# A spectral filter kernel: sums spread over the periods, and the masked products moved from VectorE to GpSimd

## The edit

`parts_before` gives the parts other slots: forward groups one slot later, backward groups two slots later, with one slot left without parts before the backward transform. The strip sums are ordered by `strips_of` and `strips_at`, at most one a period, between the second and third slot; the squares have one buffer instead of two. `root` stands between those slots too and takes 12 steps instead of 14. ScalarE takes the magnitude in a step of its own after the MLP's work of the slot; magnitudes have two buffers and o2 has three. VectorE makes the maximum and compares it with the threshold; GpSimd multiplies o2 by that mask. `fold` is in two halves, two slots apart, and reloads are issued at other periods. On TensorE the second mixing matmul of the spectrum stands ahead of the first.

```diff
@@ -856,10 +856,11 @@
 INVERSES = HALF // HB
 SETS = 4
 RUNS = B * L
-SQ = 2
+SQ = 1
 N_WLOAD = 22
 RSQRT_GUESS = 0x5F3759DF
-ROOT_STEPS = 14
+CUBIC = 3.0 / 8.0
+ROOT_STEPS = 12
 
 
 
@@ -885,19 +886,22 @@
 
 
 U_INVERSE, U_FORWARD, U_SPECTRUM, U_BACKWARD, U_NEXT, U_END = 0, 4, 20, 39, 55, 59
+REST_SLOTS = (5, 7, 17, 18)
+FORWARD_SLOT, SPECTRUM_SLOT, BACKWARD_SLOT = 19, 23, 43
+NEXT_SLOTS = (47, 48, 51, 53)
 
 
 def parts_before(slot):
 
-    if slot <= 18:
-        return sum(slot > s for s in (2, 4, 16, 17))
-    if slot <= 22:
-        return U_FORWARD + 4 * (slot - 18)
-    if slot <= 41:
-        return U_SPECTRUM + slot - 22
-    if slot <= 45:
-        return U_BACKWARD + 4 * (slot - 41)
-    return U_NEXT + sum(slot > s for s in (45, 46, 50, 52))
+    if slot <= FORWARD_SLOT:
+        return sum(slot > s for s in REST_SLOTS)
+    if slot <= SPECTRUM_SLOT:
+        return U_FORWARD + 4 * (slot - FORWARD_SLOT)
+    if slot <= BACKWARD_SLOT:
+        return min(U_SPECTRUM + slot - SPECTRUM_SLOT, U_BACKWARD)
+    if slot <= NEXT_SLOTS[0]:
+        return U_BACKWARD + 4 * (slot - BACKWARD_SLOT)
+    return U_NEXT + sum(slot > s for s in NEXT_SLOTS)
 
 
 def parts_in(q, s):
@@ -944,13 +948,31 @@
 FIRST_ROOT, END_ROOT = -7, SETS * RUNS - 1
 
 
-def squares_before(r, kind, u):
-
-    n = sum(2 * has_second(m + 1) + 2 * has_first(m + 7) for m in range(FIRST_ROOT, r))
-    return n + (u if kind == 1 else 2 * has_second(r + 1) + u)
+
+
+def strips_of(r):
+    if (r + 1) % SETS:
+        order = ((1, 0, 3), (2, 0, 2), (1, 1, 1), (2, 1, 0))
+    else:
+        order = ((2, 0, 2), (1, 0, 1), (1, 1, 1), (2, 1, 0))
+    return [(kind, u, lag) for kind, u, lag in order if (has_second(r + 1) if kind == 1 else has_first(r + 7))]
+
+
+def strips_at(n, q):
+
+    r = SETS * n + (q + 2) // 4
+    lag = (1 - q) % 4
+    return [(r, kind, u) for kind, u, at in strips_of(r) if at == lag] if FIRST_ROOT <= r < END_ROOT else []
+
+
+def squares_before(r, kind=None, u=None):
+
+    n = sum(len(strips_of(m)) for m in range(FIRST_ROOT, r))
+    return n if kind is None else n + [(k, v) for k, v, _ in strips_of(r)].index((kind, u))
 
 
 def root_step(nc, dve, step, n, view, j):
+
 
     V = nc.vector
     total, total_sq, v, r = (view(q) for q in range(4))
@@ -966,12 +988,18 @@
         ins = V.tensor_scalar(r.bitcast(I32), v.bitcast(I32), 1, None, ALU.logical_shift_right)
     elif j == 4:
         ins = V.tensor_scalar(r.bitcast(I32), r.bitcast(I32), -1.0, float(RSQRT_GUESS), ALU.mult, ALU.add)
-    elif j % 3 == 2:
+    elif j in (5, 9):
         ins = V.tensor_tensor(total, r, r, ALU.mult)
-    elif j % 3 == 0:
-        ins = V.scalar_tensor_tensor(out=total, in0=total, scalar=-0.5, in1=v, op0=ALU.mult, op1=ALU.mult)
+    elif j == 6:
+        ins = V.tensor_tensor(total, total, v, ALU.mult)
+    elif j == 7:
+        ins = V.scalar_tensor_tensor(out=total, in0=total, scalar=-10.0 / 3.0, in1=total, op0=ALU.add, op1=ALU.mult)
+    elif j == 8:
+        ins = V.scalar_tensor_tensor(out=r, in0=total, scalar=5.0, in1=r, op0=ALU.add, op1=ALU.mult)
+    elif j == 10:
+        ins = V.scalar_tensor_tensor(out=total, in0=total, scalar=-0.5 * CUBIC ** 3, in1=v, op0=ALU.mult, op1=ALU.mult)
     else:
-        ins = V.scalar_tensor_tensor(out=r, in0=total, scalar=1.5, in1=r, op0=ALU.add, op1=ALU.mult)
+        ins = V.scalar_tensor_tensor(out=r, in0=total, scalar=1.5 * CUBIC, in1=r, op0=ALU.add, op1=ALU.mult)
     n[0] += 1
     return ins.then_inc(step, 1)
 
@@ -1009,8 +1037,8 @@
         stage = sb("stage", [P, 2, SH, C])
         xf = sb("xf", [P, BANK])
         o1 = sb("o1", [P, BANK])
-        o2 = sb("o2", [P, 2, 4, 2, C])
-        mag = sb("mag", [P, 4, 2, C])
+        o2 = sb("o2", [P, 3, 4, 2, C])
+        mag = sb("mag", [P, 2, 4, 2, C])
         ends = sb("ends", [P, 2, 2, C])
         stat = sb("stat", [P, 4, SETS, 2, 2 * SH])
         ident, dft_w, dft_h, dft_hi, idft_e, idft_o, sym_e, sym_o = (
...
@@ -1193,28 +1222,50 @@
                     G.tensor_tensor(to, strip_of(n, k, u).rearrange("p h c -> p c h"), std.broadcast_to([P, C, SH]),
                                     ALU.mult).then_inc(s_y, 1)
 
-                def fold(n, k):
+                def fold(n, k, half):
                     number, m = SETS * (n + 2) + k, SH if k else SH - 1
-                    pool.wait_ge(s_y, 2 * number + 2)
                     yn, here = y[n % 2], slice(113 - SH * k, 113 - SH * k + m)
                     mirrored = slice(P - here.start, P - here.stop, -1)
-                    if k == 0:
-                        G.tensor_copy(yn[:, :, HALF:HALF + 1], upper[:, :, SH - 1:SH])
-                    G.tensor_tensor(yn[:, :, here], yn[:, :, mirrored], upper[:, :, 0:m], ALU.subtract)
-                    G.tensor_tensor(yn[:, :, mirrored], yn[:, :, mirrored], upper[:, :, 0:m], ALU.add).then_inc(s_fold, 1)
+                    if half == 0:
+                        pool.wait_ge(s_y, 2 * number + 2)
+                        if k == 0:
+                            G.tensor_copy(yn[:, :, HALF:HALF + 1], upper[:, :, SH - 1:SH])
+                        G.tensor_tensor(yn[:, :, here], yn[:, :, mirrored], upper[:, :, 0:m], ALU.subtract)
+                    else:
+                        G.tensor_tensor(yn[:, :, mirrored], yn[:, :, mirrored], upper[:, :, 0:m], ALU.add
+                                        ).then_inc(s_fold, 1)
+
+                def spectrum(n, t):
+                    for j in ((t - 3,) if t < N_CHUNK + 1 else (t - 3, t - 2)):
+                        if 0 <= j < N_CHUNK:
+                            masked(n, j)
+
+                def masked(n, j):
+                    before, mask = N_CHUNK * n, mag[:, j % 2, :, 0]
+                    kw, lo = first_kw(j), 1 if j < 2 else 0
+                    pool.wait_ge(s_top, 2 * (before + j + 1))
+                    if j < 2:
+                        ins = G.tensor_tensor(ends[:, 1 - j], o2[:, j % 3, 0], mask[:, 0:1].broadcast_to([P, 2, C]), ALU.mult)
+                    if j > 0:
+                        for r in range(2):
+                            to = slice(r * HALF + kw + lo, r * HALF + kw + 4)
+                            ins = G.tensor_tensor(y[n % 2][:, :, to].rearrange("p c k -> p k c"), o2[:, j % 3, lo:4, r],
+                                                  mask[:, lo:4], ALU.mult)
+                    ins.then_inc(s_masked, 1)
 
                 for n, q in periods():
                     Q = BLOCKS * n + q
-                    if 0 <= Q + 2 < BLOCKS * RUNS:
-                        normalise(Q + 2)
+                    m, k = (n, q // 4 - 1) if q >= 4 else (n - 1, SETS - 1)
+                    comes = -2 <= m and m + 2 < RUNS
                     for s in range(4):
-                        parts(n, q, s, inverse, other, other, other)
-                    if q % 4 >= 2:
-                        m, k = (n, q // 4 - 1) if q >= 4 else (n - 1, SETS - 1)
-                        if -2 <= m and m + 2 < RUNS:
-                            next_y(m, k, q % 4 - 2)
+                        parts(n, q, s, inverse, other, spectrum, other)
+                        if s == 0 and 0 <= Q + 2 < BLOCKS * RUNS:
+                            normalise(Q + 2)
+                        if s in (0, 2) and comes:
+                            if q % 4 == 2:
+                                next_y(m, k, s // 2)
                             if q % 4 == 3:
-                                fold(m, k)
+                                fold(m, k, s // 2)
 
             @block.vector
             def _(dve):
@@ -1272,10 +1323,9 @@
                     if 0 <= j < N_CHUNK:
                         k = chunk(j)
                         dve.wait_ge(s_mix2, before + j + 1)
-                        if j >= 2:
-                            dve.wait_ge(s_masked, before + j - 1)
-                            dve.wait_ge(s_mag, before + j - 1)
-                        V.tensor_tensor(o2[:, j % 2, 0:k].rearrange("p k r c -> p k (r c)"), four(bank[3])[:, 0:k],
+                        if j >= 3:
+                            dve.wait_ge(s_masked, before + j - 2)
+                        V.tensor_tensor(o2[:, j % 3, 0:k].rearrange("p k r c -> p k (r c)"), four(bank[3])[:, 0:k],
                                         mix2_b[:, layer_of(n), None, :].broadcast_to([P, k, P]), ALU.add
                                         ).then_inc(s_o2, 1)
                     if t == 10:
@@ -1287,25 +1337,12 @@
                             masks(n, j)
 
                 def masks(n, j):
-                    m1, before = y[n % 2], N_CHUNK * n
-                    k, kw = chunk(j), first_kw(j)
+                    before = N_CHUNK * n
+                    k, top = chunk(j), mag[:, j % 2, :, 0]
                     dve.wait_ge(s_mag, before + j + 1)
-                    if j:
-                        dve.wait_ge(s_masked, before + j)
-                    V.tensor_tensor(mag[:, 0:k, 0], mag[:, 0:k, 0], mag[:, 0:k, 1], ALU.max).then_inc(s_top, 1)
```

(113 more changed lines are left out.)

## What the kernel has to compute

```python
xn = _ln(xp, ln1w, ln1b)                      # over the 64 channels
xf = jnp.fft.rfft2(xn, axes=(1, 2), norm='ortho')
o1r = relu(einsum(xr, w1[0]) - einsum(xi, w1[1]) + b1[0])
o1i = relu(einsum(xr, w1[1]) + einsum(xi, w1[0]) + b1[1])
o2r = einsum(o1r, w2[0]) - einsum(o1i, w2[1]) + b2[0]
o2i = einsum(o1r, w2[1]) + einsum(o1i, w2[0]) + b2[1]
mask = ((jnp.abs(o2r) > THR) | (jnp.abs(o2i) > THR)).astype(o2r.dtype)
xs = jnp.fft.irfft2(jax.lax.complex(o2r * mask, o2i * mask), s=(H, W), axes=(1, 2), norm='ortho')
x = residual + jnp.transpose(xs, (0, 3, 1, 2))
xp2 = _ln(jnp.transpose(x, (0, 2, 3, 1)), ln2w, ln2b)
h = jax.nn.gelu(xp2 @ mw1 + mb1, approximate=False)
return x + jnp.transpose(h @ mw2 + mb2, (0, 3, 1, 2))
```

## Where the time went without the edit

| | before |
|---|---|
| time, median of 3 | 4529.1 us (4519.93 to 4529.73) |
| profiled execution, its time / span | 4515.77 us / 4513.4 us |
| PE busy | 3473.9 us (77%) |
| DVE busy | 2696.1 us (60%) |
| ACT busy | 2367.0 us (52%) |
| POOL busy | 1345.5 us (30%) |
| granted TensorE clock, mean | 0.903 |
| 2470 to 2690 us of the span: PE, DVE, ACT, POOL busy | 179.68, 136.65, 113.73, 68.64 us of 220 |

### One profiled run, no edit

How to read it: one execution, slowest core, us unless ns; L and a number is a source line. 1 busy time by engine, 2 the same in 40 slices (tenths; PEclk the granted TensorE clock), 3 DMA queues, 4 the chain that set the end, 5 groups by cost and what they waited for, 6 DMA issues and landing times. The chain is left out here.

```text
span 4513.4 us, 54272 instructions
## 1 busy us (share of the span) xinstructions
PE 3473.9 (77%) x18664; PEld 2086.5 (46%) x18664; DVE 2696.1 (60%) x4587; ACT 2367.0 (52%) x3944; POOL 1345.5 (30%) x853
## 2 busy tenths in 40 slices
PE   4925587878787878787778787878787879877659
PEld 1714353535353535353444444444444445434427
DVE  3826575757575757464556666656665665537848
ACT  1925464645454545454545454545454546555638
POOL 3313314141414141313223232323232322114332
PEclk9957798989898989898889998989998999999869
DMA  8831101010101010212111010101010101134498
GB/s 237 271 131 44 50 29 45 31 52 24 52 24 52 24 52 24 79 52 89 48 42 61 24 52 24 52 24 52 24 52 24 52 25 51 48 128 179 129 261 249
DMA packets 235118, 334.16 MB, mean 74 GB/s; under 512 B 38624, under 2 KB 163680, under 8 KB 228720
## 3 DMA queue, kind: packets, MB, share of 16 engines
q1 hardware_dynamic: 198112, 298.44, 19.5%
q10 hardware_dynamic: 28784, 18.44, 1.7%
q0 software_dynamic: 7968, 13.99, 1.2%
HBM read 183.99 MB, written 146.80 MB: 73 GB/s over the span
## 5 line engine op out<-in xcount | busy, mean ns | idle before, releaser
L1181 POOL TENSOR_TENSOR a_y<-a_x,a_stat 128x512 f32<-128x512 f32 x256 | 272.2, 1064 | 1731.2 <-DVEq L1351 1345.7
L1634 PE MATMUL a_result<-a_hidden,a_down 128*64 128x512 f32 x2048 | 572.0, 684 | 203.7 <-DVE a_x L1319 203.7
L1623 PE MATMUL a_wide<-a_yc,a_up_fold 64*128 64x512 f32 x2048 | 608.4, 670 | 70.1 <-ACT a_hidden L1455 68.9
L1455 ACT ACTIVATE a_hidden<-a_wide,a_up_b 128x1024 f32<-128x1024 f32 x512 | 566.8, 1107 | 150.8 <-PE a_wide L1623 150.6
L1338 DVE TENSOR_REDUCE a_stat<-a_sq 128x16 f32<-128x1024 f32 x256 | 311.3, 1216 | 362.9 <-ACT a_sq L1487 362.9
L1613 PE MATMUL a_bank<-a_dft_hi,a_y 128*128 128x128 f32 x2048 | 274.9, 299 | 212.0 <-DVE a_y L1305 212.0
L1468 ACT ACTIVATE a_delta<-a_result,a_down_b 128x512 f32<-128x512 f32 x256 | 175.6, 686 | 471.2 <-PE a_result L1634 471.2
L1442 ACT ACTIVATE a_mag<-a_o 128x512 f32<-128x512 f32 (+1 forms) x272 | 166.2, 611 | 478.5 <-DVE a_y L1305 411.1
L1278 DVE TENSOR_TENSOR a_o<-a_bank,a_mix_b 128x512 f32<-128x512 f32 (+1 forms) x272 | 180.9, 665 | 340.5 <-PE a_bank L1587 333.0
L1580 PE MATMUL a_bank<-a_xf,a_mix_fold 128*128 128x512 f32 (+1 forms) x544 | 304.6, 642 | 99.8 <-ACT a_xf L1435 99.8
L1613 PEld LDWEIGHTS a_bank<-a_dft_hi,a_y 128*128 128x128 f32 x2048 | 263.3, 212 | 250.7 <-DVE a_y L1305 215.8
(11 more groups left out here) (185 smaller groups left out, 6219.8 us busy)
## 6 DMA issues: line engine op xcount, KB each, us to landing
a_x<-rows SPq DMA_DIRECT2D x112, 512.0 KB, 4.3
rows<-a_x SPq DMA_DIRECT2D x112, 512.0 KB, 2.9
box_x<-in_x SPq DMA_DIRECT2D x64, 256.0 KB, 4.2
turned<-box_o SPq DMA_DIRECT2D x64, 256.0 KB, 3.5
a_y<-turned SPq DMA_DIRECT2D x16, 1024.0 KB, 9.5
box_x<-rows SPq DMA_DIRECT2D x16, 1024.0 KB, 24.1
turned<-box_work SPq DMA_DIRECT2D x64, 256.0 KB, 2.0
box_x<-turned SPq DMA_DIRECT2D x64, 256.0 KB, 3.8
```

Of the source, the lines that this page charges most:

```text
L1181: G.tensor_tensor(rows(y2[:, i % 2]), x[:, row:row + HB], r[:, :, None].broadcast_to([P, HB, C]), ALU.mult).then_inc(s_y2, 1)
L1455: A(hidden[:, i % 2, j], wide[:], ACT.Gelu, bias=up_b2[:, l, j:j + 1]).then_inc(s_hid, 1)
L1623: mm = M(wide[:, half * BANK:(half + 1) * BANK], up_fold[cs, l, j * P:(j + 1) * P], yc[cs, i % 2], start=True, stop=True)
L1634: mm = M(result[half * C:(half + 1) * C, :], down[:, l, j, :], hidden[:, i % 2, j, half * BANK:(half + 1) * BANK], start=j == 0, stop=j == ...
```

## Expected

It took TensorE, running in short bursts between hand-overs, as the bound. Off 4529 us it took 8 us of the backward transform's wait and 3 to 4 of the residual's, 11.5 us x 16 = 184, giving 4345 us, range 4210 to 4490.

## Timing with the edit

Faster: a run takes 12.5% less time than it did.

| | before | changed |
|---|---|---|
| time, median | 4524.5 us | 3955.6 us |
| ratio, 95% interval | | 0.8749 [0.8728, 0.8771] |
| profiled span | 4513.4 us | 3953.8 us |
| PE busy | 3473.9 us | 3359.4 us |
| DVE / ACT / POOL busy | 2696.1 / 2367.0 / 1345.5 us | 2409.8 / 2378.0 / 1706.6 us |

What follows compares the result with a forecast made beforehand.

Steps and rivals of the forecast that it cites:

- The backward transform waits 13 us a run for the last products, and 8 of them go: TensorE's backward transform, once in each of 16 runs: of its 13 us wait for VectorE's last masked products, 8 us go.
- The wait for the residual add, 12.7 us a run, falls by 3 to 4: TensorE's second MLP matmul waits 12.7 us per run for VectorE's residual add; 3 to 4 us of it go.
- 184 us in all: The summed gain on TensorE's two waits: 11.5 us a run x 16 runs, on a path that sets the end.
- GpSimd's products cost 0.75 us each and about 25 us a run: On GpSimd: two 256-element multiplies at 0.75 us each, some 25 us per run on an engine busy 66 of 220.
- The compare that stays on VectorE: On VectorE: a compare per chunk comes back, estimated at 0.3 us each, under 100 us in all.
- ScalarE's wait of 411 us for the masked products is mostly off the path: On ScalarE: its 411 us of waiting for masked products is mostly off the path and counts for nothing.
- GpSimd's queue holds up each chunk, 4600 us: Rival: GpSimd's queued products, slowing VectorE too, hold up each chunk 0.4 us beyond the gains, 4600 us; chance of slower 0.11.

## Review

### Why the prediction was wrong: the right waits, sized without the ring and the clock

The main cause of the 569 us is the new order of work, not the move of the masked products. With the products back on VectorE and all else as changed, the kernel took 4038.7 us: 486 us of the gain stayed. The products' move was worth 83 us in the new order, and 60 us in the old one. Of the new order, the places of the squares and sums of the norms are worth 128 us and the order of two matmuls 27 us; how most of the rest is shared among its parts is not settled.

- **"The backward transform waits 13 us a run for the last products, and 8 of them go."** The size is right: 212.0 us over 16 runs became 70.5, so 8.8 a run. Its reasons were the lighter VectorE, the sums out of the way and the free slot. The move alone, in the kernel before, took the wait to 143.3 us. In the changed kernel no single reason carries it; with one undone at a time the wait stayed down: 63.1 us with the old slots (and 3947.0 us for the kernel), 62.3 with the products on VectorE, 71.8 with sums and roots back at the period's end. With the old places of squares and sums, the old slots, the old matmul order and the old place of the magnitude together it was 133.7 us. So the parts stand in for each other, and the number was in part luck.
- **"The wait for the residual add, 12.7 us a run, falls by 3 to 4."** It fell, and the term was mis-sized: 203.7 us became 72.2, which is 8.2 a run. It was read as VectorE being crowded, and the move put alone into the kernel before did bring it to 143.4 us; in the new order the move made no difference to it (72.5 us with the products on VectorE). What the reading missed is a ring. In the kernel before, TensorE's down-projection waited for the residual add, ScalarE's delta (the copy of the projection's result with its bias) for the projection, the square behind the delta in ScalarE's queue, VectorE's sum for the square, and the next residual add behind the sum. The row that told it was VectorE's own wait of 362.9 us for squares, which the sum did not use; it is 6.2 us after. In the changed kernel, putting the sums and roots back at the period's end cost 57 us, and putting the squares back behind the delta as well made that 128 us, with the wait for squares back at 372.6 us and that for the residual at 141.4. So in the changed kernel the ring is worth 128 us of time and 69 of the 131.5 us of this wait; what took the other 62 is not shown.
- **"184 us in all."** The failed step: the sum held two of TensorE's waits and nothing else. Also gone are 99.2 us of waiting for xf (ScalarE's copy that the first mixing matmul of the spectrum reads), 28.1 us of waiting for hidden (the gelu's output) and the 57.9 us in which the forward transform waited for VectorE; one wait, at the start of the spectrum, grew by 33.5 us. All waits of TensorE in the Fourier blocks fell by 449 us, of which the two that were summed make 273.
- **TensorE's busy time was held constant.** It fell by 114.5 us for the same matmuls, while the mean granted clock rose from 0.903 to 0.937; the down-projection's matmuls went from a mean of 684 ns to 623. In the kernel before, eight of them took 3.48 us at a granted clock of 0.55, near the lower of the two levels, 1.2 of 2.4 GHz, right after TensorE had stood for 3.91 us, and 1.94 us at full clock where it had not stood. The Trainium skill (TensorE: Matmul & The Clock Gate, "What's actually happening") says that the throttled state is the default and that activity releases it. The traces agree, with 0.55 after the stand and 1.00 without one. Over the whole change this is 0.26 us of busy time for each microsecond of wait removed (114.5 / 449). That is no fixed rate: with the move alone in the kernel before, the waits fell by 81 us, the mean clock was 0.902, and the busy time rose by 23 us.
- **"GpSimd's products cost 0.75 us each and about 25 us a run."** Right for the products: 732 ns, 362.0 us in all, 22.6 a run. The compare that stays on VectorE was put under 100 us and took 122.4. It stretches beside GpSimd: at the median of 294 ns its 256 full-size instructions would take 75 us by an estimate, and they took 119.3.
- **"ScalarE's wait of 411 us for the masked products is mostly off the path."** The runs agree. With the move and the second magnitude buffer put alone into the kernel before, this wait fell from 411.1 to 63.5 us, and the kernel gained 60 us in all. The place of the magnitude on ScalarE made no difference: with it back where it was the kernel took 3956.0 us against 3955.6. The second buffer was not run alone.
- **"GpSimd's queue holds up each chunk, 4600 us."** It did not come. By its own terms, 0.4 us on each of 272 chunks, it would be 109 us and 4638 us. With the products on VectorE the backward transform waited 62.3 us for them, and 70.5 us with them on GpSimd. Against that, the move took TensorE's wait for o2 (VectorE's sum of the second mixing matmul and its bias) from 66.7 to 6.7 us, and it shortened the end of the spectrum and the backward transform by 4.9 us a run, which is nearly all of its 83 us.

What stays open: the place of squares and sums (128 us), TensorE's matmul order (27 us), the magnitude (0) and the slots (-9) add up to 146 us, and undone together they cost 152 us. Between that kernel, 4107.2 us, and the kernel before with the move alone, 4464.9 us, lie 358 us. Between the two traces TensorE's waits fell by 235 us (hidden 72, the forward transform's for VectorE 58, xf 54, the residual 31) and its busy time by 124 us. In the 358 us are the spreading of the strips over the periods, worth 68 us when put into the kernel before alone, and parts that no run took apart: reloads issued at other periods (VectorE's waits for them were 83.1 us in the kernel with the move alone, 24.5 us in the one with the four undone), the squares and sums that stay early in the one period of a run with two strips, the halved fold and the second multiply of `next_y` one period sooner, the normalising one slot later, the first forward groups of TensorE waiting for one inverse group fewer, ScalarE's first copy into the stage moved ahead in its period, two root steps fewer, and the one buffer of squares, which both kernels have and for which ScalarE waited 117.9 us with the strips bunched and 35.9 with them spread. How the 358 us are shared is not settled.

### What to carry to other kernels

When several engines each wait a few microseconds for the next, follow the waits round until they come back to the first: an operation that stands in an in-order queue behind one that waits for another engine closes a ring, and moving it one place ahead can be worth more than making anything faster. Price such a change by every wait of the bounding engine, and look at its clock too: TensorE lost 449 us of waits here and 114.5 us of busy time on top. A wait of another engine shows where a ring is and not what it costs: with the squares put back behind the delta and the sums already late, VectorE waited 366 us more for squares and the kernel took 71 us more. A change of many parts is told apart by undoing parts in the new kernel and by adding them to the old one: the same spreading that belongs to a 569 us gain brought 68 us while the ring stood. Where most of a gain is left between the two, as the 358 us here, it stays without an owner.

### What the runs showed of the hardware

GpSimd's work stretches some work of VectorE many times over. In the changed kernel a compare of 128x256 elements, with source and result in SBUF and a median of 294 ns, took 2.83 us beside one multiply of GpSimd (timelines of GpSimd and of VectorE):

```profile
1986.54 3.03 POOL L1222 TENSOR_TENSOR a_y<-a_stage,a_stat 128x1024 f32<-128x1024 f32 x1
...
1986.89 2.83 DVE L1345 TENSOR_SCALAR a_mag<-a_mag 128x256 f32<-128x256 f32 x1
```

Not all work is hit. These sums ran within another such multiply of 2.85 us at their usual 1.21 us:

```profile
2040.26 2.85 POOL L1222 TENSOR_TENSOR a_y<-a_stage,a_stat 128x1024 f32<-128x1024 f32 x1
...
2041.00 1.21 DVE L1375 TENSOR_REDUCE a_stat<-a_sq 128x16 f32<-128x1024 f32 x1
```

The Trainium skill (Advanced Engine Details and Errata, "Mode Summary") says that VectorE's second SBUF port is shared with GpSimd, and that the modes of VectorE that use it and GpSimd's instructions block each other. The two fences agree with it, though no run here told the mode of an instruction. Over the whole trace, the 225 full-size compares with next to no GpSimd work beside them took 294 ns on average, and the 30 that ran beside it for nine tenths of their time or more took 1748 ns. GpSimd itself lost little: its masked products, mean 732 ns, had a median of 736 and a maximum of 922.
